# Second and third attention of a four-layer network: two groups of probability transposes placed ahead of the first bank of scores in each tile

## The chip, the cores and the metric

The kernel runs on one core of a Trainium2 chip. The metric is device time in microseconds (us) from launch to end of one execution of the whole program; the median of three executions of the kernel before is 1720.79 us.

The core has five engines that run beside each other, each through its own queue in order: PE (TensorE: matrix products, and transposes as products with an identity), ACT (ScalarE), DVE (VectorE), POOL (GpSimd) and SP (SyncE, DMA issue). They meet by semaphores only. An instruction that waits holds back all that stands behind it in the queue of its engine.

## What is computed

The input `x` is (2, 1024, 256). Four layers follow each other; each adds an attention to `x` and then a feed-forward, both of a layer norm of `x`. Three of the four attentions are ordinary ones, with 16 heads and only 77 keys per batch, and they are alike but for scaling, side factor and mask:

```python
# first attention (side factor, mask)
att = einsum('bhqd,bhkd->bhqk', q, k) / sqrt(64);  att = att * attention_weights
att = softmax(where(attention_mask, -inf, att));   out = einsum(att, v) @ Wo + bo
# second attention (no mask, no biases)
logits = einsum('bthk,bfhk->bhft', k, q); weights = softmax(logits); out = einsum(weights, v, Wo)
# third attention (mask; head size 16)
scores = where(mask, -1e15, q @ k.T / sqrt(16)); out = softmax(scores) @ v @ Wo + bo
```

A fourth attention, of another kind (a tanh sum over 77 text positions), stands between the second and the third with three feed-forwards around it.

## The kernel before

**Folding.** Since there are only 77 keys, `attention(L)` first multiplies the projections into the keys and values. `A` (256 x 1232, 1232 = 16 heads x 77 keys) takes a normalised row of `x` straight to all its scores, `VO` (1232 x 256) takes all probabilities straight to the output. What is left per tile of 128 rows is: layer norm, scores, softmax, transposing the probabilities, product with `VO`. There are 16 tiles. In this document "first", "second" and "third" attention are the three calls of `attention`, with names beginning `a0_`, `a1_`, `a3_`; the names of tiles in the profile leave the digit out. The second runs its tiles from about 565 to 732 us of the span, the third from about 1447 to 1616 us.

**Split products.** `matmul_split` (L271 to L274) makes one product of near full precision from three: high by high (L272), high by low (L273) and low by high (L274), where the low part is what rounding to the fast format left over. Scores are always split. `L.split_out` is true for the second and the third attention only, and there the product with `VO` is split too, so that the transposed probabilities `pT` need a low part `pT_lo`, which DVE works out.

**One tile's way.** The steps of a tile, with engine and line:
- DVE statistics (L761 to L766), POOL `rstd` (L845), DVE `lnx` (L755).
- PE `turn_lnx` (L597): two transposes; ACT `lnT` (L807); DVE `lnT_lo` (L729).
- PE `scores(g)` (L600) for the three banks g = 0, 1, 2: 6, 6 and 4 heads, which is 462, 462 and 308 columns, six products each. In the second attention ACT copies each bank to `sc` (`take_scores`, L797). In the third DVE does, adding the mask (`of_scores`, L709).
- DVE row maximum per head `mx` (L697 or L718); POOL subtracts it (L839); ACT exponential into `pr` (L813); DVE sum (L734) and reciprocal (L738); POOL multiplies (L834), which makes the probabilities (`probs_done`).
- PE `turn(k)` (L628) for k = 0, 1, 2: 4, 4 and 2 transposes of probabilities; ACT `take_pT(k)` (L784, L786); DVE `low(k)` (L682, L684).
- PE `product(k)` for k = 0, 1, 2 (L272 to L274 with `a_VO`): 12, 12 and 6 products; DVE adds the result to `x` (L745).

**Order.** Each engine runs one function per tile step t (`body(t, u)`), written out by hand, through `pipeline(eng, NT, 6, 2, body)` (L58): steps 0 to 5 written out, then a loop on the engine with two steps per pass, then 6 steps written out. Within a step each call works on another tile. While PE turns the probabilities of tile n, it works on the scores of tile n+2 and the transposes of `lnx` of tile n+3; ACT takes the exponential of tile n+1, and DVE the sum of tile n+1. The order in PE's step is the one the change touches (L650 to L659):

```python
scores(0)
turn(0)
turn(1)
scores(1)
turn_lnx()
product(0)
turn(2)
scores(2)
product(1)
product(2)
```

ACT's step is: `take_scores(0)`, `take_pT(0)`, `take_pT(1)`, `take_scores(1)`, `lnT`, exponential, `take_pT(2)`, `take_scores(2)`. `take_scores` does nothing in the first and third attention. DVE's step is: `of_scores(0)`, `low(0)`, `low(1)`, `of_scores(1)`, `lnT_lo`, sum and reciprocal, `low(2)`, `of_scores(2)` with the maximum, addition to `x` and its statistics (L239), `lnx`, statistics. POOL's step is: multiply (L834), subtract (L839), `rstd` (L845).

`turn(0)` waits for `probs_done`; `scores(g)` waits only for the step before it (`lnT_lo`, and the bank taken). No DMA is issued per tile in the second and third attention. A barrier of all engines stands ahead of and behind the tiles.

Of the kernel before, what the change touches and what calls it, by code (L numbers as in the profile page):

```python
# [79 lines left out]
def live(t, lag, n):  # L80

    return not isinstance(t, int) or 0 <= t - lag < n


def has_before(t, k):

    return not isinstance(t, int) or t >= k


def build(nc, d, only=range(8)):  # L90
    ctx = ExitStack()
    with ctx:
# [40 lines left out]
        def bank(i, a=0, n=BANK):  # L133
            return psum[:, i * BANK + a:i * BANK + a + n]
# [173 lines left out]
        def attention(L):  # L308
# [275 lines left out]
            def pe_main(eng):  # L584
# [3 lines left out]
                def body(t, u):  # L588
# [11 lines left out]
                    def scores(g):  # L600
                        if not live(t, 1, NT):
                            return
                        T, i = t - 1, 1 - u
                        b = T // TB
                        if g == 0:
                            eng.wait_ge(s["lnT_lo_taken"], T0 + T + 1)
                        if has_before(T, 1):
                            eng.wait_ge(s["sc_freed"], 3 * (T0 + T - 1) + g + 1)
                        o, h0, h1 = BANKS[g]
                        w = (h1 - h0) * S2  # L610
                        for kt in range(KT):
                            ins = matmul_split(eng, psum[:, o:o + w], lnT[i][:, kt, :], lnT_lo[i][:, kt, :],
                                               A[:, kt, bass.ds(b, 1), h0 * S2:h1 * S2], A_lo[:, kt, bass.ds(b, 1), h0 * S2:h1 * S2],
                                               kt == 0, kt == KT - 1)
                        ins.then_inc(s["sc_ready"], 1)
# [31 lines left out]
                        if k == 2:  # L647
                            ins.then_inc(s["out_ready"], 1)

                    scores(0)  # L650
                    turn(0)
                    turn(1)
                    scores(1)
                    turn_lnx()
                    product(0)
# [2 lines left out]
                    product(1)  # L658
                    product(2)  # L659
                pipeline(eng, NT, 6, 2, body)  # L660
            parts["tensor"].append(pe_main)

# [3 lines left out]
            def dve_main(eng):  # L666
                eng.wait_ge(x_loaded, 16 * B)

                def body(t, u):
# [47 lines left out]
                                eng.wait_ge(s["sc_steps"], SC0 + NSC * T + 1)  # L717
                            eng.tensor_reduce(mx[:, i, :], v, AX, ALU.max).then_inc(s["sc_steps"], 1)  # L718

                    of_scores(0)  # L720
                    low(0)
                    low(1)
                    of_scores(1)
                    if live(t, 2, NT):
# [48 lines left out]
            def act_main(eng):  # L773
                def body(t, u):
                    def take_pT(k):
                        if not live(t, 3, NT):
                            return
                        T, i = t - 3, 1 - u
                        if k == 0 and has_before(T, 2):
                            eng.wait_ge(s["out_ready"], T0 + T - 1)  # L780
                        eng.wait_ge(s["pT_ready"], 3 * (T0 + T) + k + 1)
                        o = (3 + (i + k) % 2) * BANK
                        full = [r for r in PGROUPS[k] if r < NR - 1]
                        ins = eng.activation(pT[i][:, full[0]:full[-1] + 1, :].rearrange("p a n -> p (a n)"), psum[:, o:o + len(full) * P], ACT.Copy)  # L784
                        if k == 2:
                            ins = eng.activation(pT[i][0:lastrows, NR - 1, :], psum[0:lastrows, o + P:o + 2 * P], ACT.Copy)  # L786
                        ins.then_inc(s["pT_taken"], 1)
                    def take_scores(g):

                        if L.mask_value is not None or not live(t, 1, NT):  # L790
                            return
                        T, i = t - 1, 1 - u
                        o, h0, h1 = BANKS[g]
                        if g == 0 and has_before(T, 2):
                            eng.wait_ge(s["exp_done"], T0 + T - 1)
                        eng.wait_ge(s["sc_ready"], 3 * (T0 + T) + g + 1)
                        eng.activation(sc[i][:, h0 * S2:h1 * S2], psum[:, o:o + (h1 - h0) * S2], ACT.Copy).then_inc(s["sc_freed"], 1)  # L797
                    take_scores(0)
                    take_pT(0)
                    take_pT(1)  # L800
                    take_scores(1)
                    if live(t, 0, NT):
                        T, i = t, u
                        eng.wait_ge(s["lnT_ready"], T0 + T + 1)
                        if has_before(T, 2):
                            eng.wait_ge(s["sc_ready"], 3 * (T0 + T - 1))
                        eng.activation(lnT[i][:].rearrange("p a n -> p (a n)"), bank(7, 0, KT * P), ACT.Copy).then_inc(s["lnT_taken"], 1)  # L807
                    if live(t, 2, NT):
                        T, i = t - 2, u
                        eng.wait_ge(s["shifted"], T0 + T + 1)  # L810
                        if has_before(T, 2):
                            eng.wait_ge(s["pT_ready"], 3 * (T0 + T - 1))
                        eng.activation(pr[i][:, 0:HK], sc[i][:], ACT.Exp).then_inc(s["exp_done"], 1)  # L813
                    take_pT(2)
                    take_scores(2)
                pipeline(eng, NT, 6, 2, body)
# [1646 lines left out]
```

## Time and profile before

| | |
|---|---|
| median of three executions | 1720.79 us |
| the three | 1718.42, 1720.79, 1722.74 us |
| the profiled execution, its own time | 1718.23 us |
| its span, first to last instruction | 1716.4 us |
| PE busy | 1455.2 us (85% of the span) |
| DVE busy | 1150.2 us (67%) |
| ACT busy | 752.5 us (44%) |
| POOL busy | 386.2 us (23%) |

The shares are means over stages that differ much. For this change only two stages of some 165 us each count, so the rows to read are those in order of time inside them: start, duration, engine, line, operation, output and inputs, how many were merged, and in square brackets how long the engine had been idle before it and what ended that. A row without brackets started right behind the one before it. Matmul durations overlap (they are pipelined), so the distance from one start to the next is the time that a matmul takes.

### The profile page before, as it was taken

Reading aid. Unit: us, or ns where it says so; the run is one execution under the profiler, and the core shown is the slowest. Engines: PE = TensorE matmul, PEld = TensorE weight load, DVE = VectorE, ACT = ScalarE, POOL = GpSimd, SP = SyncE. Lnnn points to the kernel's source line nnn. Section 1 sums busy time; section 2 is a strip of 40 time slices with the busy share of each in tenths; the row PEclk is TensorE's granted clock in tenths of the full one; section 3 lists DMA queues with packets and bytes.
Section 4 is the critical chain, followed back from the end, with each engine's and each line's share of the span. In section 5 each row is a group of like instructions: output and inputs, shape, how many; then the busy total and the mean of one; then the engine's idle time right before and its main releaser. Section 6 shows DMA issues by size and latency. Waiting matters only on the chain.

```text
span 1716.4 us, 23484 instructions
## 1 busy us (share of the span) xinstructions
PE 1455.2 (85%) x7932; PEld 1107.0 (64%) x7932; DVE 1150.2 (67%) x2348; ACT 752.5 (44%) x1172; POOL 386.2 (23%) x255
## 2 busy tenths in 40 slices
PE   6888877999998799877879998998997976888555
PEld 6676766888877688865335555655655864778523
DVE  4688868656666588723665757656645656899786
ACT  1222234222222344422987986876872103323284
POOL 1244435322221355410010000000000001555302
PEclk9899988999998899989899999999998998999876
DMA  7421201000000200040000000000000010000001
GB/s 241 148 72 37 69 19 80 1 1 0 0 0 1 73 1 0 0 177 0 1 1 1 1 1 1 0 1 1 1 1 1 1 53 1 1 0 0 1 0 49
DMA packets 33380, 44.47 MB, mean 26 GB/s; under 512 B 11779, under 2 KB 29317, under 8 KB 30742
## 3 DMA queue, kind: packets, MB, share of 16 engines
q1 hardware_dynamic: 33302, 43.44, 7.7%
q8 instruction: 47, 0.77, 0.2%
q14 instruction: 31, 0.25, 0.0%
HBM read 41.34 MB, written 2.10 MB: 25 GB/s over the span
## 4 chain that ended last, share of the span: by engine, by line
PE 40%; issue 24%; DVE 22%; ACT 7%; POOL 5%; DVEq 1%; POOLq 0%; DMA 0%; ACTq 0%; SPq 0%
PE psum L272 7%; PE psum L274 6%; PE psum L273 6%; PE psum L1643 4%; PE psum L1692 4%; POOL f_h_lo L1202 3%; PE psum L1622 3%; DVE a_sm L734 2%; DVE a_sc L715 2%; PE psum L646 2%; PE psum L486 2%; PE psum L478 1%; PE psum L628 1%; ACT a_ring L1733 1%; ACT a_pr L813 1%
## 5 line engine op out<-in xcount | busy, mean ns | idle before, releaser
L1740 ACT ACTIVATE a_ring<-a_fT,a_txt 128x512 f32<-128x512 f32 x306 | 194.2, 712 | 2.8 <-PE psum L1643 2.8
L1923 DVE TENSOR_SCALAR a_ring<-a_fT,a_txt 128x512 f32<-128x512 f32 x310 | 128.7, 482 | 86.6 <-PE psum L1643 86.3
L1733 ACT ACTIVATE a_ring<-a_ring 128x2048 f32<-128x2048 f32 (+1 forms) x80 | 146.9, 1854 | 33.2 <-DVE a_ring L1923 32.8
L1643 PE MATMUL psum<-a_ring,a_wide 128*32 128x512 f32 x1232 | 153.6, 602 | 8.3 <-ACT a_ring L1733 5.8
L784 ACT ACTIVATE a_pT<-psum 128x512 fp32r<-128x512 f32 (+1 forms) x144 | 65.7, 490 | 210.9 <-PE psum L628 210.8
L834 POOL TENSOR_TENSOR a_pr<-a_pr,a_rs 128x1232 f32<-128x1232 f32 x48 | 108.0, 2250 | 167.4 <-DVE a_rs L738 167.4
L1789 POOL TENSOR_TENSOR rstd<-ve,mhalf 128x4 f32<-128x4 f32 x12 | 13.0, 1084 | 550.8 <-DVE ve L1878 550.8
L839 POOL TENSOR_TENSOR a_sc<-a_sc,a_mx 128x1232 f32<-128x1232 f32 x48 | 108.7, 2264 | 63.1 <-DVE a_mx L718 55.9
L1692 PE MATMUL psum<-f_wd,m_h 128*128 128x256 f32 x512 | 121.0, 379 | 0.3 <-DVE x L2003 0.2
L272 PE MATMUL psum<-a_A,a_lnT 128*128 (+2 forms) x288 | 116.6, 405 | 4.9 <-DVE a_lnT_lo L729 4.8
L272 PE MATMUL psum<-a_VO,a_pT 128*128 (+1 forms) x320 | 94.6, 296 | 30.4 <-DVE a_pT_lo L682 29.7
L1692 PEld LDWEIGHTS psum<-f_wd,m_h 128*128 128x128 f32 x512 | 96.8, 189 | 16.3 <-issue 0.6
L273 PE MATMUL psum<-a_A_lo,a_lnT 128*128 (+2 forms) x288 | 104.2, 362 | 0.0
L274 PE MATMUL psum<-a_A,a_lnT_lo 128*128 (+2 forms) x288 | 104.1, 361 | 0.0
L1202 POOL TENSOR_TENSOR f_h_lo<-f_h,f_h_hi 128x512 fp32r<-128x512 f32 x48 | 63.7, 1326 | 171.8 <-ACT f_h_hi L1170 171.8
L272 PE MATMUL psum<-m_lnT,f_wg_hi 128*128 128x512 f32 x192 | 91.3, 476 | 6.7 <-DVE m_lnT_lo L1892 4.2
L1643 PEld LDWEIGHTS psum<-a_ring,a_wide 128*32 128x32 f32 x1232 | 33.6, 109 | 91.9 <-issue 62.1
L1181 ACT ACTIVATE f_th<-psum 128x512 f32<-128x512 f32 x48 | 28.7, 598 | 144.8 <-PE psum L274 144.6
L273 PE MATMUL psum<-a_VO_lo,a_pT 128*128 (+1 forms) x320 | 90.3, 282 | 0.0
L274 PE MATMUL psum<-a_VO,a_pT_lo 128*128 (+1 forms) x320 | 90.2, 282 | 0.0
L646 PE MATMUL psum<-a_VO,a_pT 128*128 (+3 forms) x320 | 85.9, 421 | 2.5 <-DVE x L745 2.1
L272 PEld LDWEIGHTS psum<-a_VO,a_pT 128*128 128x128 f32 x320 | 61.1, 191 | 37.7 <-issue 27.4
(316 smaller groups left out, 3682.8 us busy)
## 6 DMA issues: line engine op xcount, KB each, us to landing
a_fs<-in_fside SPq DMA_DIRECT2D x8, 1232.0 KB, 6.4
a_mk<-in_mask SPq DMA_DIRECT2D x4, 616.0 KB, 8.5
a_wk<-in_a_Wk SPq DMA_DIRECT2D x2, 1024.0 KB, 4.9
a_wv<-in_a_Wv SPq DMA_DIRECT2D x2, 1024.0 KB, 7.0
a_wqT<-in_a_WqT SPq DMA_DIRECT2D x2, 1024.0 KB, 9.0
a_wo<-in_a_Wo SPq DMA_DIRECT2D x2, 1024.0 KB, 10.8
x<-in_x SPq DMA_DIRECT2D x2, 1024.0 KB, 13.6
f_wg<-in_f_wg SPq DMA_DIRECT2D x1, 2048.0 KB, 8.3
```

What stands on the lines that cost most here:

```text
L272: eng.matmul(out, w_hi, v_hi, start=start, stop=False, skip_group_check=True)
L273: eng.matmul(out, w_hi, v_lo, start=False, stop=False, skip_group_check=True)
L274: return eng.matmul(out, w_lo, v_hi, start=False, stop=stop, skip_group_check=True)
L646: ins = eng.matmul(bank(5 + i, 0, D), pT[i][0:rows, r, :], v, start=r == 0, stop=r == NR - 1)
L834: eng.tensor_tensor(v, v, rs[:, i, :].unsqueeze(2).broadcast_to([P, H, S2]), ALU.mult).then_inc(s["probs_done"], 1)
L839: eng.tensor_tensor(v, v, mx[:, i, :].unsqueeze(2).broadcast_to([P, H, S2]), ALU.subtract).then_inc(s["shifted"], 1)
L1202: eng.tensor_tensor(h_lo[m % 4][:], h[m % 2][:], h_hi[m % 4][:].bitcast(F32), ALU.subtract).then_inc(lo_done, 1)
L1643: ins = eng.matmul(bank(RHO)[32 * q:32 * q + 32], wide[:, e, 31 - r:63 - r], ring[i % RING][:, q, :], start=k == 0, stop=r == last and e = ...
L1692: ins = eng.matmul(bank(O0 + q // 2, D * (q % 2), D), h[j % 4][:, P * q:P * q + P], d3[:, k, :], start=k % 2 == 0 and q % 2 == 0, stop=k % ...
L1733: eng.activation(to[:, 0:len(ts), :], to[:, 0:len(ts), :], ACT.Tanh).then_inc(tanh_done, 1)
L1740: ins = eng.activation(to[:, q, :], fT[c % 2][:, e, :], ACT.Tanh, bias=txt[:, e, col:col + 1])
L1923: ins = eng.tensor_scalar(ring[i % RING][:, q, :], fT[c % 2][:, e, :], txt[:, e, col:col + 1], None, ALU.add)
```

## The change

In PE's step `turn(0)` and `turn(1)` come ahead of `scores(0)` where `L.split_out` is true, that is in the second and the third attention. On DVE `low(0)` changes places with `of_scores(0)` under the same condition; `of_scores(0)` does something in the third alone. On ACT `take_scores(0)` moves behind both `take_pT`, which touches the second attention alone. Nothing is added or removed, and no semaphore's count changes.

```diff
@@ pe_main
-                    scores(0)
-                    turn(0)
-                    turn(1)
+                    if L.split_out:
+                        turn(0)
+                        turn(1)
+                        scores(0)
+                    else:
+                        scores(0)
+                        turn(0)
+                        turn(1)
                     scores(1)
                     turn_lnx()
                     product(0)
@@ dve_main
-                    of_scores(0)
-                    low(0)
+                    if L.split_out:
+                        low(0)
+                        of_scores(0)
+                    else:
+                        of_scores(0)
+                        low(0)
                     low(1)
                     of_scores(1)
@@ act_main
-                    take_scores(0)
                     take_pT(0)
                     take_pT(1)
+                    take_scores(0)
                     take_scores(1)
```

PE, the beginning of a step in the second attention, before. `a_A` with `a_lnT` are scores, `a_pr` the probabilities that are transposed, `a_lnx` the normalised rows, `a_VO` with `a_pT` the product:

```order
L272 MATMUL psum<-a_A,a_lnT_164 128x462
L273 MATMUL psum<-a_A_lo,a_lnT_164 128x462
L274 MATMUL psum<-a_A,a_lnT_lo_166 128x462
L628 MATMUL psum<-ident,a_pr_170 128x128 x8
L272 MATMUL psum<-a_A,a_lnT_164 128x462
...
L274 MATMUL psum<-a_A,a_lnT_lo_166 128x462
L597 MATMUL psum<-ident,a_lnx_161 128x128 x2
L272 MATMUL psum<-a_VO,a_pT_172 128x256
```

and now:

```order
L274 MATMUL psum<-a_VO,a_pT_lo_173 128x256
L628 MATMUL psum<-ident,a_pr_170 128x128 x8
L272 MATMUL psum<-a_A,a_lnT_164 128x462
...
L274 MATMUL psum<-a_A,a_lnT_lo_166 128x462
L597 MATMUL psum<-ident,a_lnx_161 128x128 x2
L272 MATMUL psum<-a_VO,a_pT_172 128x256
```

The eight transposes of probabilities stood between the two first banks of scores (six products each); now they come right behind the last product of the step before, and all twelve products of scores stand behind them.

ACT, one step of the second attention, before. `a_sc` are scores taken from PSUM, `a_pr` the exponential:

```order
L797 ACTIVATE a_sc_168<-psum 128x462
L784 ACTIVATE a_pT_172<-psum 128x512 x2
L797 ACTIVATE a_sc_168<-psum 128x462
L807 ACTIVATE a_lnT_163<-psum 128x256
L813 ACTIVATE a_pr_169<-a_sc_167 128x1232
```

and now:

```order
L792 ACTIVATE a_pT_172<-psum 128x512 x2
L805 ACTIVATE a_sc_168<-psum 128x462 x2
L815 ACTIVATE a_lnT_163<-psum 128x256
L821 ACTIVATE a_pr_169<-a_sc_167 128x1232
L792 ACTIVATE a_pT_172<-psum 128x128
```

(The lines of the changed kernel are 5 to 8 higher here.) Both copies of scores now stand directly ahead of `lnT` and the exponential.

DVE, one step of the third attention, before. `a_sc` with `a_ma` is the masked copy of a bank of scores, `a_sm` the sum:

```order
L709 TENSOR_TENSOR a_sc_274<-psum,a_ma_257 128x462
L682 TENSOR_TENSOR a_pT_lo_280<-psum,a_pT_278 128x512 x2
L709 TENSOR_TENSOR a_sc_274<-psum,a_ma_257 128x462
L729 TENSOR_TENSOR a_lnT_lo_271<-psum,a_lnT_269 128x256
L734 TENSOR_REDUCE a_sm<-a_pr_275 128x16
```

and now:

```order
L687 TENSOR_TENSOR a_pT_lo_280<-psum,a_pT_278 128x512
L714 TENSOR_TENSOR a_sc_274<-psum,a_ma_257 128x462
L687 TENSOR_TENSOR a_pT_lo_280<-psum,a_pT_278 128x512
L714 TENSOR_TENSOR a_sc_274<-psum,a_ma_257 128x462
L737 TENSOR_TENSOR a_lnT_lo_271<-psum,a_lnT_269 128x256
```

The first half of `pT_lo` now comes one operation earlier; the second half, the sum and all behind them keep their places.

## Rows read from the trace of the kernel before

**Rows 1.** PE in order of time, second attention, one step and the tail.

```profile
642.18 0.38 PE L272 MATMUL psum<-a_A,a_lnT 128*128 x1
...
643.45 1.04 PE L628 MATMUL psum<-ident,a_pr 128*128 128x128 f32 x8
644.24 0.46 PE L272 MATMUL psum<-a_A,a_lnT 128*128 x1
...
645.59 0.38 PE L597 MATMUL psum<-ident,a_lnx 128*128 128x128 f32 x2
646.38 0.38 PE L272 MATMUL psum<-a_VO,a_pT 128*128 x1 [0.41 <-DVE a_pT_lo L682]
...
716.45 1.09 PE L628 MATMUL psum<-ident,a_pr 128*128 128x128 f32 x8 [1.02 <-POOL a_pr L834]
```

**Rows 2.** ACT in order of time, the same step.

```profile
646.24 0.38 ACT L807 ACTIVATE a_lnT<-psum 128x256 fp32r<-128x256 f32 x1
646.51 1.24 ACT L813 ACTIVATE a_pr<-a_sc 128x1232 f32<-128x1232 f32 x1
```

**Rows 3.** DVE in order of time, this step and the next.

```profile
647.78 1.44 DVE L734 TENSOR_REDUCE a_sm<-a_pr 128x16 f32<-128x1232 f32 x1 [0.60 <-ACT a_pr L813]
...
652.01 2.19 DVE L755 TENSOR_SCALAR a_lnx<-x,mv,rstd 128x256 f32 x1
...
655.38 1.29 DVE L682 TENSOR_TENSOR a_pT_lo<-psum,a_pT 128x512 fp32r<-128x512 f32 x2 [0.45 <-issue]
...
656.91 1.43 DVE L734 TENSOR_REDUCE a_sm<-a_pr 128x16 f32<-128x1232 f32 x1
```

**Rows 4.** POOL in order of time, second attention.

```profile
594.58 2.25 POOL L834 TENSOR_TENSOR a_pr<-a_pr,a_rs 128x1232 f32<-128x1232 f32 x1 [4.89 <-DVE a_rs L738]
...
649.58 2.25 POOL L834 TENSOR_TENSOR a_pr<-a_pr,a_rs 128x1232 f32<-128x1232 f32 x1 [3.49 <-DVE a_rs L738]
651.79 2.25 POOL L839 TENSOR_TENSOR a_sc<-a_sc,a_mx 128x1232 f32<-128x1232 f32 x1
...
658.71 2.25 POOL L834 TENSOR_TENSOR a_pr<-a_pr,a_rs 128x1232 f32<-128x1232 f32 x1 [3.15 <-DVE a_rs L738]
...
705.77 2.25 POOL L834 TENSOR_TENSOR a_pr<-a_pr,a_rs 128x1232 f32<-128x1232 f32 x1 [4.96 <-DVE a_rs L738]
...
714.14 2.25 POOL L834 TENSOR_TENSOR a_pr<-a_pr,a_rs 128x1232 f32<-128x1232 f32 x1 [3.91 <-DVE a_rs L738]
```

**Rows 5.** Stretches: length; busy PE, PEld, DVE, ACT, POOL; granted clock, DMA share, GB/s.

```profile
724.00:728.00 4.00, 2.96 (x18) 2.72 (x19) 1.29 (x2) 1.09 (x2) 0.00 (x0) 0.82 0.00 0
...
1468.00:1470.00 2.00, 2.00 (x8) 1.68 (x7) 1.01 (x2) 0.00 (x0) 0.06 (x1) 0.50 0.03 8
```

**Rows 6.** POOL in order of time, third attention.

```profile
1473.43 2.25 POOL L834 TENSOR_TENSOR a_pr<-a_pr,a_rs 128x1232 f32<-128x1232 f32 x1 [5.37 <-DVE a_rs L738]
...
1482.00 2.25 POOL L834 TENSOR_TENSOR a_pr<-a_pr,a_rs 128x1232 f32<-128x1232 f32 x1 [3.52 <-DVE a_rs L738]
...
1522.49 2.25 POOL L834 TENSOR_TENSOR a_pr<-a_pr,a_rs 128x1232 f32<-128x1232 f32 x1 [4.35 <-DVE a_rs L738]
...
1582.60 2.25 POOL L834 TENSOR_TENSOR a_pr<-a_pr,a_rs 128x1232 f32<-128x1232 f32 x1 [3.89 <-DVE a_rs L738]
...
1591.64 2.25 POOL L834 TENSOR_TENSOR a_pr<-a_pr,a_rs 128x1232 f32<-128x1232 f32 x1 [4.57 <-DVE a_rs L738]
```

**Rows 7.** PE in order of time, third attention, one row of a step.

```profile
1527.73 0.38 PE L597 MATMUL psum<-ident,a_lnx 128*128 128x128 f32 x2
```

**Rows 8.** ACT in order of time, the same step.

```profile
1528.52 1.22 ACT L813 ACTIVATE a_pr<-a_sc 128x1232 f32<-128x1232 f32 x1
```

**Rows 9.** DVE in order of time, the same step.

```profile
1527.93 0.64 DVE L709 TENSOR_TENSOR a_sc<-psum,a_ma 128x462 f32<-128x462 f32 x1
1528.49 1.28 DVE L682 TENSOR_TENSOR a_pT_lo<-psum,a_pT 128x512 fp32r<-128x512 f32 x2
...
1530.56 1.43 DVE L734 TENSOR_REDUCE a_sm<-a_pr 128x16 f32<-128x1232 f32 x1
```

## The prediction

> **What bounds the kernel now.** I read the page for the two stages that the change touches, and then these stages in order of time, engine by engine. They make some 165 us each of 1716.4. Number the tiles by n and let P(n) be the start of POOL's multiplication (L834) that makes the probabilities of tile n. The distance from one P to the next is the pace of a stage.
>
> In the second attention P(1) is at 594.58 and P(13) at 705.77 [rows 4]: 111.19 us for 12 tiles, 9.27 each. The reader should see two paths from P(n) to P(n+1).
>
> The first runs over DVE and POOL alone. POOL multiplies, and subtracts directly behind it (649.58, 651.79) until 654.04; DVE's `lnx` (L755) began at 652.01 and ends at 654.20 [rows 3, 4]; statistics, `low(0)` at 655.38, and the sum at 656.91, which waited for nothing, lead to the next multiplication at 658.71 [rows 3, 4]. That is 9.13 us, 0.45 of them the gap at the head of DVE's loop [rows 3], so 8.68 in the other step of each pass.
>
> The second runs over PE and ACT. PE begins its step at 642.18, has `turn_lnx` at 645.59, ACT follows with `lnT` at 646.24 and the exponential at 646.51, and DVE's sum starts at 647.78 after 0.60 us of waiting for it [rows 1 to 3]; the multiplication follows at 649.58 [rows 4]. PE does not wait for POOL here: `scores(0)` fills the time until the probabilities are there, and PE waits only at `product(0)`, for DVE's `low(0)` (0.41 us) [rows 1].
>
> **The change part by part.**
>
> *PE, second attention, steady tiles.* From the head of PE's step to `turn_lnx` there are 3.41 us in either order: `scores(0)` 1.27, eight transposes 0.79, `scores(1)` 1.35 [rows 1]. What changes is when the head may start. It was free of POOL; now it is `turn(0)`, which needs the multiplication of its own tile. That lasts 2.25 us [rows 4], and where PE did wait for it, the transposes started at 716.45, 0.06 behind its end at 714.14 + 2.25 = 716.39 [rows 1, 4]. There the eight transposes took 1.09 instead of 1.04 [rows 1], so I add 0.05. All scores and `turn_lnx`, which used to go on behind the multiplication's back, now stand behind this wait, and with them ACT's `lnT` and its exponential, for which the next multiplication waits. This closes a loop over all four engines: 2.31 (multiplication and its signal) + 3.46 (PE) + 0.92 (`turn_lnx` to exponential, 645.59 to 646.51) + 1.27 (exponential to sum) + 1.80 (sum, reciprocal, signal: 647.78 to 649.58) [rows 1 to 4] = 9.76 us. No P(n+1) can come sooner than 9.76 after P(n) as long as a tile has scores and `turn_lnx`, n = 0 to 12. It is longer than the path over DVE and POOL (9.13 and 8.68), so it sets the pace. Twelve tiles: 12 x 9.76 = 117.12, less 111.19, is **+5.9 us**. Without the 0.05 it is +5.3.
>
> *Its end.* From P(13) to P(14) there are scores but no `lnT`, 0.27 us on ACT (646.24 to 646.51) [rows 2]: 9.76 - 0.27 = 9.49 against 8.37 (705.77 to 714.14) [rows 4], **+1.1**. Behind that no tile has scores, and nothing changes.
>
> *Its beginning.* PE has nothing to do while the very first probabilities are made, and comes back at half clock. `scores(0)` used to lie ahead of this gap and now lies behind it. At full clock it costs its 1.27 us [rows 1], at half clock about twice that, 2.5; the third attention's beginning shows a granted clock of 0.50, 1.2 GHz, from 1468 to 1470 [rows 5]. These are the ends; PE is back at full clock soon, and part of what stood at half clock moves out of it, so I take **+1.5**, for each of the two stages.
>
> *ACT.* `take_scores(0)` moves behind both `take_pT`. It used to run beside PE's transposes and now runs beside `scores(1)` (1.35 us), which ends behind it: nothing. If this cover failed, the exponential would be one copy later per tile, at the least the 0.38 of `lnT` [rows 2], +5 or more over 13 tiles.
>
> *DVE and PE, third attention.* There DVE also copies the scores, which makes the path over DVE and POOL longer, and the sum does not wait for the exponential: P at 1522.49, exponential at 1528.52 for 1.22 us, thus until 1529.74, sum at 1530.56 [rows 6, 8, 9]. `turn_lnx` to exponential is 0.79 (1527.73 to 1528.52) [rows 7, 8]. Behind the wait for POOL it starts at 1522.49 + 2.31 + 3.46 + 0.79 = 1529.05 and ends at 1530.27, 0.29 before DVE asks. The steady tiles stay as they are: **0**. That `low(0)` comes 0.56 us earlier (1528.49 - 1527.93) [rows 9] lets `product(0)` start earlier, but PE then waits for POOL at the next head; `of_scores(0)` is only swapped with it and the sum stands where it stood. If the 0.29 were missing and 0.3 more, ten tiles would add 3.
>
> *Third attention, ramps.* The four-engine loop is here 2.31 + 3.46 + 0.79 + 1.27 + 1.80 = 9.63 us. Two distances are shorter than that although their tiles have scores and `turn_lnx`: P(1) to P(2), 1473.43 to 1482.00, 8.57; P(12) to P(13), 1582.60 to 1591.64, 9.04 [rows 6]. They grow by 1.06 and 0.59. P(13) to P(14) has scores that DVE must copy before its sum; between nothing and 1.1, as in the second attention, I take 0.5. With 1.5 at the beginning: **+3.65**.
>
> *Rule and row on the shared port.* `lnx` took 2.19 us and ended 0.16 behind POOL's subtraction [rows 3, 4], so DVE was held until POOL had finished. The Trainium skill, "SBUF — State Buffer", section "SBUF: two separate sides", says that VectorE and GpSimd share one port pair as an exclusive lock and whoever starts first keeps it for the whole instruction. By that rule the hold stays, since POOL's two operations still run without a gap ahead of `lnx`, and this is what I assume for the third attention's path over DVE and POOL, hence the 0 of its steady tiles; if `lnx` were free there instead, the path would shrink below 9.63 and the loop would rule there too, with a gain against now.
>
> **Sum.** 5.9 + 1.1 + 1.5 + 3.65 = 12.2 us. The profiled execution took 1718.23 us, 2.6 below the median of the three runs; its own time would become 1730.4, and on the median 1720.79 + 12.2 = **1733.0 us**. The bounds of the unknown terms are 1.27 and 2.5 for each beginning (-0.5 to +2.0 together), 0 and 0.05 for the transposes (-0.7), 0 and 1.1 for the last ramp (-0.5 to +0.6), 0 and 3 for the missing 0.29: +10.5 to +17.8, or 1731.3 to 1738.6.
>
> **The rivals.**
>
> *Only the ramps pay.* If PE reached the head of its step later than POOL's end anyway, the steady tiles would cost nothing; then only 1.1 + 1.5 + 3.65 stay, some +6, 1727.0, and 1725 where the ramps too are smaller than taken. For it: at 642.18 PE came to its head just as a multiplication ended. Against it: the head can't start ahead of POOL's end, however late PE comes, so 9.76 is a floor for each single tile, and the tiles now take 9.27.
>
> *The clock falls.* PE gets a second wait per tile. Where PE was busy 2.96 of 4 us the granted clock fell to 0.82 on average (724 to 728) [rows 5]. PE's work per tile is at most 8.9 us (9.27 less a wait of 0.41 as in [rows 1]); of 9.76 it is 91%, so I don't expect a fall. If the clock fell once in every third tile, each fall would double part of PE's 3.41 us, about 1.5 to 3.4 us each; four to eight falls over both stages add 6 to 27: 1739 to 1760. The Trainium skill, "TensorE: Matmul & The Clock Gate", section "A second HAM failure mode: psum-queue depth-cycling", reports a kernel in which frequent short idles between groups of matmuls made the clock swing; by that rule this rival would come true in the steady tiles too; in the trace before, the row that shows a fall with PE partly busy is from the tail, where the scores are missing.
>
> *Faster: `low(0)` sets the pace.* If PE's products, released by `low(0)`, were what the third attention waits for, `low(0)` 0.56 earlier would give 0.56 per steady tile, 11 x 0.56 = 6.2 us, and if in the second attention the earlier `take_pT` covered the wait for POOL: 1714.6. For it: PE does wait for `low(0)` [rows 1]. It decides where DVE's sum waits for the exponential; in the third attention it does not [rows 9], and in the second `low(0)` is not late because of `pT` but behind `lnx` on DVE.
>
> **How the numbers follow.** A difference of 0.3% (5.2 us) is about what a measurement of this kernel tells from none. Forecast 0.76; only the ramps 0.12 (half of it within 0.3%, the rest just above); the clock falls 0.07; faster or equal through `low(0)` 0.05, of which 0.03 faster by over 0.3%. So faster 0.03, same 0.10, slower 0.87. The range takes in the bounds above, most of the ramp case at its low end and the noise of a median: 1725 to 1739.
>
> **What would show it.** In the second attention all distances from P(1) to P(13) are 9.7 to 9.8 us; PE waits 9.76 - 8.86 = 0.9 us or more per tile, most of it for POOL at `turn(0)`; and DVE's sum waits for the exponential in every tile: DVE is there 7.33 behind P (656.91 - 649.58) or 0.45 sooner, the exponential has ended 7.96 behind P, so by 0.6 to 1.1. In the third the steady distances stay as they are, and PE waits for POOL at the head there too, while its waits for `low(0)` shrink. Wrong would be: PE at `turn(0)` without a wait; a granted clock below 1.00 inside the steady tiles; the sum waiting for the exponential in the third attention; or distances under 9.7 in the second.

## The result, and the profile after

| | before | changed |
|---|---|---|
| median | 1719.82 us (1718.42 to 1722.74, 4 executions) | 1734.19 us (1733.0 to 1740.34, 4 executions) |
| profiled execution, span | 1718.23, 1716.4 us | 1733.0, 1731.2 us |

The ratio is 1.0089 [1.0074, 1.0105]: slower, by 14.4 us between medians and 14.8 between spans. The forecast was 1733.0, with a range of 1725 to 1739. A second series of the changed kernel gave 1735.35 against 1720.46, ratio 1.0084 [1.007, 1.0098] (`e13_changed_again`).

The sums of busy time hardly moved. From the page of the changed kernel, busy time by engine and the chain that ended last:

```profile
PE 1459.6 (84%) x7932; PEld 1109.9 (64%) x7932; DVE 1153.1 (67%) x2348; ACT 754.0 (44%) x1172; POOL 385.9 (22%) x255
...
PE 36%; issue 26%; DVE 21%; POOL 8%; ACT 7%; DVEq 1%; POOLq 0%; DMA 0%; ACTq 0%; SPq 0%
```

PE is busy 4 us longer than before and POOL not at all, so most of the time went into waits. The one line of PE that the change moves shows them: idle time of PE ahead of the transposes of probabilities (L628) inside the second attention, in us and times, by what ended it, of the changed kernel:

```profile
  POOL a_pr L842: 19.6, 16
```

and of the kernel before:

```profile
  POOL a_pr L834: 6.1, 3
```

Now PE waits there for POOL in each of the 16 tiles, where before it did so only at the beginning and in the tail.

**The steady tiles of the second attention.** POOL in order of time, changed kernel (the line of the multiplication is L842 now):

```profile
645.76 2.25 POOL L842 TENSOR_TENSOR a_pr<-a_pr,a_rs 128x1232 f32<-128x1232 f32 x1 [3.85 <-DVE a_rs L746]
...
655.59 2.25 POOL L842 TENSOR_TENSOR a_pr<-a_pr,a_rs 128x1232 f32<-128x1232 f32 x1 [3.77 <-DVE a_rs L746]
657.80 2.25 POOL L847 TENSOR_TENSOR a_sc<-a_sc,a_mx 128x1232 f32<-128x1232 f32 x1
...
665.43 2.25 POOL L842 TENSOR_TENSOR a_pr<-a_pr,a_rs 128x1232 f32<-128x1232 f32 x1 [3.85 <-DVE a_rs L746]
```

PE in order of time:

```profile
648.15 1.09 PE L628 MATMUL psum<-ident,a_pr 128*128 128x128 f32 x8 [0.68 <-POOL a_pr L842]
...
657.98 1.09 PE L628 MATMUL psum<-ident,a_pr 128*128 128x128 f32 x8 [1.03 <-POOL a_pr L842]
658.82 0.46 PE L272 MATMUL psum<-a_A,a_lnT 128*128 x1
...
661.44 0.38 PE L597 MATMUL psum<-ident,a_lnx 128*128 128x128 f32 x2
662.36 0.38 PE L272 MATMUL psum<-a_VO,a_pT 128*128 x1 [0.54 <-DVE a_pT_lo L687]
```

ACT in order of time:

```profile
661.64 0.56 ACT L805 ACTIVATE a_sc<-psum 128x462 f32<-128x462 f32 x1 [0.71 <-PE psum L274]
662.09 0.38 ACT L815 ACTIVATE a_lnT<-psum 128x256 fp32r<-128x256 f32 x1
662.35 1.24 ACT L821 ACTIVATE a_pr<-a_sc 128x1232 f32<-128x1232 f32 x1
```

DVE in order of time:

```profile
658.02 2.18 DVE L763 TENSOR_SCALAR a_lnx<-x,mv,rstd 128x256 f32 x1
...
661.39 1.29 DVE L687 TENSOR_TENSOR a_pT_lo<-psum,a_pT 128x512 fp32r<-128x512 f32 x2 [0.45 <-issue]
662.60 0.42 DVE L737 TENSOR_TENSOR a_lnT_lo<-psum,a_lnT 128x256 fp32r<-128x256 f32 x1
663.62 1.44 DVE L742 TENSOR_REDUCE a_sm<-a_pr 128x16 f32<-128x1232 f32 x1 [0.59 <-ACT a_pr L821]
```

The loop can be walked in these rows. Multiplication at 655.59, PE's head at 657.98 (2.39 later), `turn_lnx` at 661.44 (3.46), exponential at 662.35 (0.91), sum at 663.62 (1.27), next multiplication at 665.43 (1.81): 9.84 us. Each link waits for the one before it, and DVE stands idle for 0.59 us ahead of its sum, which the kernel before had in full only in every second step [rows 3]. `lnx` lasts 2.18 and ends 0.15 behind POOL's subtraction: it is held as before.

**The balance.** Distances from the starts of POOL's multiplication, P(n) as in the prediction:

| us | before | changed | difference | forecast |
|---|---|---|---|---|
| second: P(0) to P(1) | 9.90 | 11.04 | +1.14 | +1.5 |
| second: P(1) to P(13) | 111.19 | 117.87 | +6.68 | +5.9 |
| second: P(13) to P(14) | 8.37 | 9.47 | +1.10 | +1.1 |
| third: P(0) to P(1) | 10.38 | 11.97 | +1.59 | +1.5 |
| third: P(1) to P(2), P(12) to P(13), P(13) to P(14) | 25.49 | 27.52 | +2.03 | +2.15 |
| third: P(2) to P(12) | 100.60 | 99.81 | -0.79 | 0 |
| third: P(15) to the end | 109.32 | 110.17 | +0.85 | 0 |
| start to P(0) of the second; P(15) to P(0) of the third | 1326.03 | 1328.23 | +2.20 | 0 |

The last line is work that the change does not touch. In the traces of these kernels and their variants its two parts take 584.7 to 590.2 and 739.0 to 744.3 us, so its 2.2 are not put down to the change. But the medians differ by 14.4 and, in the second series, by 14.9 us, so some 2 us are missing there too, and whether they belong to the change stays open. The two stages and the tail together are 12.6 us longer; the forecast was 12.2.

### The profile page after: what moved, and what is told of

Its sections match the earlier page's. It is cut to its first block, busy times and chain, and to the rows that moved or that the text cites. A ratio compares the mean times of both kernels' runs of the same rounds, so it can differ in the third digit from the quotient of the medians.

```text
span 1731.2 us, 23504 instructions
## 1 busy us (share of the span) xinstructions
PE 1459.6 (84%) x7932; PEld 1109.9 (64%) x7932; DVE 1153.1 (67%) x2348; ACT 754.0 (44%) x1172; POOL 385.9 (22%) x255
## 4 chain that ended last, share of the span: by engine, by line
PE 36%; issue 26%; DVE 21%; POOL 8%; ACT 7%; DVEq 1%; POOLq 0%; DMA 0%; ACTq 0%; SPq 0%
PE psum L272 5%; PE psum L274 5%; PE psum L273 5%; PE psum L1651 4%; PE psum L1700 4%; POOL a_pr L842 3%; POOL f_h_lo L1210 3%; PE psum L1630 3%; DVE a_sm L742 2%; DVE a_sc L720 2%; PE psum L486 2%; PE psum L646 2%; ACT a_ring L1741 2%; PE psum L628 1%; PE psum L478 1%
## 5 line engine op out<-in xcount | busy, mean ns | idle before, releaser
L842 POOL TENSOR_TENSOR a_pr<-a_pr,a_rs 128x1232 f32<-128x1232 f32 x48 | 108.0, 2249 | 179.7 <-DVE a_rs L746 179.7
L628 PE MATMUL psum<-ident,a_pr 128*128 128x128 f32 x480 | 73.1, 285 | 44.9 <-POOL a_pr L842 44.8
L628 PEld LDWEIGHTS psum<-ident,a_pr 128*128 128x128 f32 x480 | 57.0, 146 | 55.9 <-POOL a_pr L842 30.1
```

Source lines behind the costliest of these rows:

```text
L628: ins = eng.transpose(psum[0:rows, o:o + P], pr[i][:, P * r:P * r + rows], ident[:])
L842: eng.tensor_tensor(v, v, rs[:, i, :].unsqueeze(2).broadcast_to([P, H, S2]), ALU.mult).then_inc(s["probs_done"], 1)
```

## The experiments

The theory is that of the prediction: PE's head waits for POOL's multiplication, and everything queued behind it (scores, `turn_lnx`, and through ACT the exponential) joins a loop of four engines. The rivals are that the swap on ACT or on DVE is to blame, that only the ramps pay, or that the clock falls.

**One stage at a time.** The changed kernel with the new order on PE and DVE in the second attention alone:

```diff
-                    if L.split_out:
+                    if L.split_out and L.mask_value is None:
```

On DVE `low(0)` is also put back behind `of_scores(0)` in the else branch, which the third attention now takes. (In the changed kernel this branch holds `of_scores(0)` alone, without the `low(0)` that the excerpt in the section on the change shows; only the first attention takes it there, where `low(0)` does nothing.)

> The new order in the second attention alone (PE and ACT); the third as before. Four-engine loop (theory): P(0) to P(15) of the second attention stays at 145.9 us as in the changed kernel, against 137.0 before, so +8.9 us, pace 9.83; the third goes back to 144.0. In all +9 us, and up to +11 if the 3.05 us that the changed kernel spends more outside both stages come with PE's new code. Rival (only the ramps pay): +2 to +3.

Measured: 1729.78 us, ratio 1.0064 [1.0047, 1.0081] against 1718.91. P(0) to P(15) of the second attention is 146.15 us (before 137.02, changed 145.94), of the third 144.09 (before 144.03). Of the 10.9 us between the medians 9.1 lie in the second attention.

And in the third alone (`is not None` in place of `is None` on PE, ACT's order put back; on DVE the swap stays in both, but in the second `of_scores(0)` does nothing):

> The new order in the third attention alone (PE and DVE); the second as before. Theory: its steady tiles are held by the path over DVE and POOL, so only ramps pay: P(0) to P(15) 146.9 against 144.0, +2.8 us. If the wait for POOL costs per tile there too: +6 or more.

Measured: 1724.83 us, ratio 1.0036 [1.0024, 1.0049]. The second attention takes 137.98 and the third 146.86, to the hundredth what the changed kernel takes. (The second is 0.96 longer than before in its first two distances, 10.40 and 9.04 instead of 9.90 and 8.52, where PE stayed longer at half clock; see below.) The two stages are independent, and by the stages some three quarters of the loss is the second's.

**One engine at a time.** PE's new order alone, DVE and ACT as before:

> PE's order new in both attentions, ACT and DVE as before. Theory: the wait for POOL is what costs, and ACT, which now must take the first bank before it may take the transposed probabilities, gets later as well: its two copies (2 x 0.54) follow the first bank, the second bank is taken 0.26 later than it could be, exponential 0.26 later, pace of the second attention 9.83 + 0.26 = 10.09, in all +3 us on the changed kernel, +18 on before. Rival (the swap on ACT and DVE is what costs): close to before, at most +3.

```diff
@@ dve_main
-                    if L.split_out:
+                    if False:
                         low(0)
                         of_scores(0)
                     else:
                         of_scores(0)
+                        low(0)
@@ act_main
+                    take_scores(0)
                     take_pT(0)
                     take_pT(1)
-                    take_scores(0)
```

Measured: 1733.2 us, ratio 1.0085 [1.0068, 1.0102]: the whole loss comes with PE's order alone. Forecast were some 3 us above the changed kernel. The medians do not show them (1733.2 against 1734.19), but the stages do: 148.46 and 148.18 us against 145.94 and 146.86, with the untouched work shorter by 2.3 and the tail by 1.1 in this trace. The steady tiles of the second take 9.99. Here ACT shows what its swap was for. ACT in order of time:

```profile
651.99 0.56 ACT L806 ACTIVATE a_sc<-psum 128x462 f32<-128x462 f32 x1 [4.65 <-PE psum L274]
652.44 1.08 ACT L793 ACTIVATE a_pT<-psum 128x512 fp32r<-128x512 f32 x2
653.40 0.58 ACT L806 ACTIVATE a_sc<-psum 128x462 f32<-128x462 f32 x1
653.83 0.42 ACT L816 ACTIVATE a_lnT<-psum 128x256 fp32r<-128x256 f32 x1
654.09 1.27 ACT L822 ACTIVATE a_pr<-a_sc 128x1232 f32<-128x1232 f32 x1
```

The copy of scores waits 4.65 us for PE's twelve products while `pT` has long been ready behind it, so the copies bunch up and the exponential starts 1.04 behind `turn_lnx` (653.05) instead of 0.91. That is 0.13 more; the distance is 0.15 longer. In the third attention the steady distances are the old ones, 9.86 and 10.33.

DVE's and ACT's new order alone (PE's condition replaced by `if False`):

> PE as before, the swaps on ACT and DVE kept. Theory: no cost, -1 to +1 us; the third attention's steady tiles may be 0.05 to 0.12 shorter, as the changed kernel has them, because the first half of pT_lo comes earlier. Rival (these swaps cost): +5 or more. Rival (low(0) sets the pace): -5.

Measured: 1718.04 us, ratio 0.9992 [0.9983, 1.0002], no difference. The third attention's steady distances are 9.80 and 10.21, as in the changed kernel, and not 9.86 and 10.33. So the 0.8 us that its steady tiles gained come from DVE's swap. DVE in order of time in the changed kernel, third attention:

```profile
1531.37 0.69 DVE L687 TENSOR_TENSOR a_pT_lo<-psum,a_pT 128x512 fp32r<-128x512 f32 x1 [0.43 <-issue]
1531.97 0.63 DVE L714 TENSOR_TENSOR a_sc<-psum,a_ma 128x462 f32<-128x462 f32 x1
...
1533.99 1.43 DVE L742 TENSOR_REDUCE a_sm<-a_pr 128x16 f32<-128x1232 f32 x1
```

The gap at the head of DVE's loop is 0.43 with `low(0)` first. With the masked copy first it is 0.55, in a step of the kernel before:

```profile
1538.26 0.64 DVE L709 TENSOR_TENSOR a_sc<-psum,a_ma 128x462 f32<-128x462 f32 x1 [0.55 <-PE psum L274]
```

The 0.12 between them are the 0.12 by which the longer distance shrinks; the shorter one, which holds no head of the loop, shrinks by 0.06, and that is not explained. The row names PE as what ended the gap, but in `e3_pe_only`, with the same order on DVE, the same gap of 0.55 stands there as "issue". That the gap is the cause is read from the rows; the run shows only that the swap is.

**Where the loop is made.** PE's new order in the ten tile steps of the engine's loop alone, the old order in the twelve written-out ones:

```diff
-                    if L.split_out:
+                    if L.split_out and not isinstance(t, int):
```

> Changed kernel, but PE has the new order only in the ten steps of its loop (tiles 3 to 12 of the probabilities), the old one in the written-out steps. Theory: the cost goes with the steps. Second attention: distances 0 to 2 back to 9.9, 8.5, 8.7, the ten of the loop at 9.83, the next back to 8.4, P(0) to P(15) 141.4 us, half of the 8.9 gone; third attention 144.0 to 144.5. In all -7 us on the changed kernel. Rival (the beginning is not what the order changes): distances as in the changed kernel.

Measured: 1723.19 us, ratio 1.0025 [1.0012, 1.0038]. P(0) to P(15) of the second is 141.28 against the 141.4 of the forecast, with 9.79, 8.52, 8.71 and 8.33 at the ends as before, and 9.80 to 9.91 in between. Ramps and steady tiles are separate costs, and both are paid. The third attention is back at 143.89 (P(12) to P(13), the last step of the loop, stays at 9.68, against which stand the 0.8 of DVE's swap), and the tail at 109.37.

**Taking a link out of the loop.** If the exponential waits for `turn_lnx` only because it stands behind `lnT` in ACT's queue, moving it ahead takes part of the loop away. The changed kernel with ACT's second attention reordered (only the calls are shown; in the kernel they stand under `L.split_out and L.mask_value is None`):

```diff
                     take_scores(0)
-                    take_scores(1)
-                    take_lnT()
-                    exponential()
+                    exponential()
+                    take_scores(1)
+                    take_lnT()
```

> Changed kernel; in the second attention ACT takes the exponential ahead of the second bank of scores. Four-engine loop (theory): the exponential no longer stands behind turn_lnx; what is left of the loop goes through lnT and lnT_lo, which DVE makes ahead of its sum, and the second bank is taken 0.35 us later: 2.39 (multiplication, signal as measured in the changed kernel) + 3.46 + 0.65 + 0.35 + 0.51 + 0.33 + 1.80 = 9.49 per tile instead of 9.83, -4 us on the changed kernel. Rival (the pace is PE's own work and its waits, or the clock): no change.

Measured: 1727.63 us, ratio 1.0038 [1.0025, 1.0051]. The steady distance falls from 9.83 to 9.43, where 9.49 was forecast. DVE in order of time shows what is late next:

```profile
664.97 0.43 DVE L737 TENSOR_TENSOR a_lnT_lo<-psum,a_lnT 128x256 fp32r<-128x256 f32 x1 [0.23 <-ACT a_lnT L812]
665.30 1.43 DVE L742 TENSOR_REDUCE a_sm<-a_pr 128x16 f32<-128x1232 f32 x1
```

The exponential (662.89 for 1.23) is done at 664.12, but the sum now stands behind `lnT_lo` in DVE's queue, and that one waits for `turn_lnx` in turn. The prediction left this wait out. Already in the changed kernel `lnT_lo` waits some 0.33 for ACT's `lnT` in every second step of the loop. DVE in order of time, changed kernel:

```profile
652.76 0.42 DVE L737 TENSOR_TENSOR a_lnT_lo<-psum,a_lnT 128x256 fp32r<-128x256 f32 x1 [0.33 <-ACT a_lnT L815]
```

So the same step once more on DVE, sum and reciprocal ahead of `lnT_lo` (calls only, under the same condition):

```diff
-                    lnT_low()
-                    sums()
+                    sums()
+                    lnT_low()
```

> As the run before, and DVE makes the sum ahead of lnT_lo, so that nothing behind the wait for POOL stands ahead of the next multiplication. Theory: the loop is cut, the pace falls to what DVE with POOL (9.13 and 8.68, less 0.33) and PE's work (8.5) allow, 8.7 to 8.9 per tile, 12 x 1.0 = -12 us and some more in the ramps against the changed kernel: at or below the kernel before, 0 to -5. Rival (a wait of PE costs wherever it is): PE still waits for POOL at its head, pace 9.5 or more.

Measured: 1720.69 us (12 executions, 1718.67 to 1727.04), ratio 1.001 [0.9999, 1.0021]. P(0) to P(15) of the second is 133.65 us, 12.3 less than in the changed kernel and 3.4 less than before, with PE's new order untouched. The loss of the steady tiles is gone although PE still has `turn(0)` first; in the steady tiles PE now comes to its head some 0.3 us behind POOL's end and does not wait there. The mean distance of the ten tiles from P(3) is 9.00, where 8.7 to 8.9 was forecast. What keeps this kernel from being a gain is the third attention, left as changed (146.81, +2.8), and the tail (110.4, +1.1).

Both edits on the kernel before, with PE's old order:

> Kernel before, in the second attention exponential and sum early in the same way, PE's order untouched. Theory: here the exponential held the sum in seven of twelve tiles by 0.6 us; pace 8.6 to 8.8 instead of 9.27, -5 to -7 us on the kernel before, and it differs little from the changed kernel with the same edit (within 3 us), since the wait for POOL no longer counts. Rival (the new order costs by itself): the changed kernel with this edit stays 9 us behind this one.

Measured: 1713.04 us (1711.78 to 1714.86), ratio 0.9961 [0.9948, 0.9974]: faster than both kernels, by 7.0 us against the 1719.99 of its series and by some 21 against the changed kernel. POOL in order of time:

```profile
638.76 2.25 POOL L851 TENSOR_TENSOR a_pr<-a_pr,a_rs 128x1232 f32<-128x1232 f32 x1 [2.81 <-DVE a_rs L740]
641.50 2.25 POOL L856 TENSOR_TENSOR a_sc<-a_sc,a_mx 128x1232 f32<-128x1232 f32 x1 [0.48 <-DVE a_mx L697]
...
647.67 2.25 POOL L851 TENSOR_TENSOR a_pr<-a_pr,a_rs 128x1232 f32<-128x1232 f32 x1 [2.32 <-DVE a_rs L740]
```

and DVE:

```profile
642.23 1.67 DVE L763 TENSOR_SCALAR a_lnx<-x,mv,rstd 128x256 f32 x1
...
645.88 1.43 DVE L736 TENSOR_REDUCE a_sm<-a_pr 128x16 f32<-128x1232 f32 x1
647.34 0.25 DVE L740 RECIPROCAL a_rs<-a_sm 128x16 f32<-128x16 f32 x1
647.51 0.36 DVE L730 TENSOR_TENSOR a_lnT_lo<-psum,a_lnT 128x256 fp32r<-128x256 f32 x1
```

The sum waits for nothing, and `lnT_lo`, which nobody needs before the next step's scores, comes behind it. The distance is 8.91 here (638.76 to 647.67) and 9.01 in the mean of the ten tiles from P(3), against 9.40 before. `lnx` still ends 0.15 behind POOL's subtraction. With this edit on both, the stage takes 133.65 with the new order and 131.18 with the old, and 1.96 of the 2.47 between them are P(0) to P(1) (10.19 and 8.23). In the medians the two differ by 7.7 us, of which the traces place 2.5 here, 2.8 in the third attention and 1.1 in the tail; the rest stays without a place. The trace of `e9_after_exp_sum_early` is of an execution at 1726.93, one of four out of twelve above 1725; in it the untouched stretch between P(15) and the third attention took 744.29 against 740.39. The forecast was a difference within 3 us; that holds for the stage, not for the medians.

**The multiplication by itself.** If POOL's multiplication is a link, halving it must shorten the changed kernel more than the one before. In the second attention it handles 8 of 16 heads; the other half of the probabilities stays unnormalised. On the changed kernel (only the arguments of the call, which stands under the condition of the second attention):

```diff
-v, v, rs[:, i, :].unsqueeze(2).broadcast_to([P, H, S2])
+v[:, 0:8, :], v[:, 0:8, :], rs[:, i, 0:8].unsqueeze(2).broadcast_to([P, 8, S2])
```

> Changed kernel; in the second attention POOL multiplies only 8 of the 16 heads (the other heads' probabilities stay unnormalised), so the operation falls from 2.25 to about 1.17 us. Four-engine loop (theory): the multiplication stands in the loop once per tile, so the pace falls by all of it, 9.83 - 1.08 = 8.75, -13 us on the changed kernel. Rival (PE's wait for POOL is mere idling, the pace is set elsewhere): less than half of that.

And the same on the kernel before:

> Kernel before with the same half multiplication in the second attention. Theory: here the multiplication stands in the loop once per two tiles (18.84 us for two, through low(0) and product(0)), so the pace falls by half of 1.08, steady 9.43 to 8.89, -6 to -7 us on the kernel before; the two kernels then lie within 2 us of each other in this stage. Rival (once per tile here as well): pace 8.35, -13 us.

Measured: 1724.89 us, ratio 1.003 [1.0019, 1.004], and 1714.31, ratio 0.9971 [0.9961, 0.9982]. The multiplication takes 1.22 instead of 2.25. Over the ten tiles from n = 3 the changed kernel's distance falls from 9.84 to 9.14, the other's from 9.40 to 9.14: the difference of their steady tiles is gone. PE's head no longer waits in the loop. PE in order of time, changed kernel with half the multiplication:

```profile
652.41 1.04 PE L628 MATMUL psum<-ident,a_pr 128*128 128x128 f32 x8
...
657.26 0.38 PE L272 MATMUL psum<-a_VO,a_pT 128*128 x1 [1.07 <-DVE a_pT_lo L687]
```

Of the 1.03 us taken off, the changed kernel gains 0.70 per tile and the other 0.26; forecast were 1.08 (8.75) and half of that (8.89), so both forecasts missed, and something else holds both at 9.14. PE's wait for `low(0)` has grown to 1.07, which hints at the way over DVE; it was not tested. Nor does the edit touch the four-engine loop alone: POOL's subtraction no longer follows the multiplication at once but waits for the maximum, and `lnx`, held behind it, takes 1.65 to 1.67 instead of 2.18. So these two runs agree with the loop, but the ones that cut it open are the stronger evidence.

**The same kernels again.**

> The kernel before, unchanged, profiled once more. P(0) to P(15) within 0.5 us of 137.0 and 144.0. The stretches around (584.7 to P(0), 741.4 between, 109.3 behind): if the 3.05 us that the changed kernel spends there come from its code, they stay as in the first trace within 0.5; if they vary from one execution to the next, some of them lie 1 to 5 us off.

Measured: 1719.28 us, ratio 0.9999 [0.999, 1.0008]; its stages are within 0.2 us of those of the kernel before, and the untouched stretches within 0.6 (585.3 and 741.3).

> The changed kernel, unchanged, profiled and timed once more. P(0) to P(15) within 0.5 us of 145.9 and 146.9, if both stages follow their loops. Around them the first trace had 585.8 to P(0), 742.4 between and 110.2 behind, 3.05 us above the kernel before. If that belongs to the program they return within 0.3 each and the time is again +15; if it belongs to the execution, some lie off and the time is nearer to +12.

Measured: 1735.35 us. All distances of the second attention from P(1) on are those of the changed kernel, within 0.06, but P(0) to P(1) is 12.53 instead of 11.04. The untouched stretches take 588.5 and 744.2 us, 2.7 and 1.7 more than in the first trace of the same program, so they vary by the execution; the median is 14.9 above the other kernel's all the same.

## Why the prediction was right, and where its terms were off

**The four-engine loop** (forecast +5.9, 9.76 per tile): right in mechanism. PE waits for POOL at every head, DVE's sum for the exponential in every tile (0.56 to 0.70; forecast 0.6 to 1.1, but in the steps without a gap on DVE 0.33 of it is the wait of `lnT_lo`), the loop can be opened on ACT and DVE (two edits, -12.3) and shortened on POOL. Measured were 9.73 to 9.89 per tile and +6.68. The term that was mis-sized is "multiplication and its signal", 2.31. The 0.06 of the signal came from a written-out step, and there it holds: PE's head at 608.88 is 0.06 behind 606.57 + 2.25, with distances of 9.73. In the engine's loop it is 0.14, 648.15 against 645.76 + 2.25. POOL and PE in order of time, written-out step of the changed kernel:

```profile
606.57 2.25 POOL L842 TENSOR_TENSOR a_pr<-a_pr,a_rs 128x1232 f32<-128x1232 f32 x1 [4.73 <-DVE a_rs L746]
```

```profile
608.88 1.09 PE L628 MATMUL psum<-ident,a_pr 128*128 128x128 f32 x8 [1.02 <-POOL a_pr L842]
```

Ten tiles of the loop at 0.08 are the 0.8 that were missing. The 0.05 of the longer transposes was right: they take 1.09 wherever PE waited.

**Its end** (+1.1): right, +1.10.

**Its beginning** (+1.5 each, bounds 1.27 and 2.5): +1.14 and +1.59, so the second attention's lies just under its lower bound. How long the half clock lasts decides it. Stretches of the changed kernel; length; busy PE, PEld, DVE, ACT, POOL; granted clock:

```profile
588.00:590.00 2.00, 1.91 (x9) 1.91 (x10) 0.98 (x6) 0.60 (x1) 2.00 (x2) 0.50 0.00 0
590.00:592.00 2.00, 2.00 (x9) 1.79 (x8) 1.26 (x2) 0.74 (x2) 0.80 (x2) 0.77 0.03 8
```

and of the same kernel in the second series:

```profile
592.00:594.00 2.00, 2.00 (x8) 1.84 (x7) 1.24 (x2) 1.17 (x2) 1.53 (x2) 0.50 0.00 0
594.00:596.00 2.00, 2.00 (x6) 1.73 (x6) 0.15 (x1) 0.56 (x1) 0.00 (x0) 0.50 0.04 8
```

There PE came back at 590.82 and stayed at 1.2 GHz until some 596.8, so that eleven of the twelve products of scores went at half speed, where in the first trace it was three. The old order had both lengths too. In the kernel before, P(0) to P(1) took 9.90 with a half clock of some 3 us; in `e2_third_only`, with the old order in this attention, PE came back at 591.24, and the distance was 10.40:

```profile
594.00:596.00 2.00, 2.00 (x8) 1.68 (x8) 0.57 (x1) 0.45 (x1) 0.00 (x0) 0.50 0.04 8
```

With a short half clock the new order thus costs 1.1 us (11.04 against 9.90), with a long one 2.1 (12.53 against 10.40), and which of the two comes was luck for the forecast.

**ACT's swap** (0): right, and by `e3_pe_only` against the changed kernel it saves 0.15 per tile once PE's order is new. **Third attention, steady tiles** (0): -0.8. The mechanism held, since the sum waits for nothing there, but the swap of `low(0)` and `of_scores(0)` was priced at nothing and goes with a shorter gap at the head of DVE's loop. Why the gap is longer with `of_scores(0)` first was not taken apart. The slack of the exponential is thinner than the 0.29 of the forecast: in the shorter step the exponential ends 0.15 before the sum. As forecast, PE waits for POOL at its head there (0.94 us), and its waits for `low(0)` shrink, from 1.35 and 1.8 to 0.5 in one step and none in the other. ACT and DVE in order of time:

```profile
1542.42 1.23 ACT L821 ACTIVATE a_pr<-a_sc 128x1232 f32<-128x1232 f32 x1
```

```profile
1543.80 1.43 DVE L742 TENSOR_REDUCE a_sm<-a_pr 128x16 f32<-128x1232 f32 x1
```

**Third attention, ramps** (+1.06, +0.59, +0.5): +0.95, +0.64, +0.44.

**The shared port**: the hold stayed, as assumed. The prediction gives the rule for all of VectorE's operations; the section "SBUF: two separate sides" of "SBUF — State Buffer" in the Trainium skill has it for those in a two-port mode or with two inputs in SBUF. Which of these `lnx` is, no run here shows; that it ends 0.15 behind POOL's subtraction the rows show.

**The rivals.** Only the ramps pay: refuted by the steady 9.83 and by `e7_loop_only`, which pays in the steady tiles without the ramps. Faster through `low(0)`: there is a gain, but of 0.8 instead of 6.2. The clock falls: not in the steady tiles, where PE pauses for POOL at its head (0.61 to 1.10 us) and again at `product(0)`, and the granted clock stays full, as in

```profile
640.00:660.00 20.00, 17.55 (x124) 16.00 (x123) 17.49 (x31) 9.02 (x19) 10.36 (x7) 1.00 0.00 0
```

By the Trainium skill, "TensorE: Matmul & The Clock Gate", section "A second HAM failure mode: psum-queue depth-cycling", frequent short idles made the clock of one kernel swing; here two pauses in every 9.8 us (1.03 and 0.54 in the step shown above) did not. In one small place the rival did come true, which the prediction had at 0: the third attention's tail. Changed kernel:

```profile
1605.00:1625.00 20.00, 16.24 (x118) 14.54 (x116) 14.10 (x28) 6.15 (x12) 11.16 (x5) 1.00 0.00 1
1625.00:1627.00 2.00, 1.26 (x6) 1.26 (x7) 1.28 (x2) 0.45 (x1) 0.00 (x0) 0.54 0.01 4
1627.00:1629.00 2.00, 2.00 (x11) 2.00 (x11) 0.00 (x0) 0.00 (x0) 0.00 (x0) 0.50 0.00 0
```

and before, at the same place of the work:

```profile
1591.00:1611.00 20.00, 17.09 (x128) 15.57 (x126) 14.48 (x28) 6.05 (x13) 11.17 (x5) 1.00 0.00 1
1611.00:1613.00 2.00, 1.21 (x10) 1.21 (x11) 1.29 (x2) 0.50 (x2) 0.00 (x0) 1.00 0.02 4
1613.00:1615.00 2.00, 2.00 (x20) 2.00 (x19) 0.78 (x3) 0.44 (x2) 0.00 (x0) 1.00 0.00 0
```

Most of the last tile's products go at half speed (11 rather than 20 in the last two us shown), PE ends 11.25 us behind P(15) instead of 8.50, and 0.85 of the 2.75 reach the end of the program. The tail is 110.2 or more in the traces of the changed kernel and of the variants that keep its PE and DVE orders in the third attention, and 109.4 or less in all others, so the fall goes with the two orders together. What in them brings it stays open. In the 20 us ahead of the two shown, PE was busy 16.24 us in the changed kernel and 17.09 before; but `e3_pe_only`, with DVE's old order, had 16.07 at the same place, the same waits behind it, and no fall:

```profile
1606.60:1626.60 20.00, 16.07 (x116) 14.20 (x114) 13.42 (x25) 6.22 (x12) 10.72 (x5) 1.00 0.00 1
1626.60:1628.60 2.00, 1.33 (x11) 1.33 (x12) 1.22 (x2) 0.38 (x1) 0.00 (x0) 1.00 0.01 4
```

**The sum** of 12.2 came out 0.4 us under the 12.6 of the stages and the tail. That closeness is in part luck: +0.8 in the second attention's steady tiles and -0.8 in the third's cancel, and the tail's +0.85 was not in it. The time of 1733.0 came out 1.2 under the median, and that is luck too: the difference of the medians is 14.4, 2.2 more than forecast, but the forecast started from 1720.79, 1.0 above the 1719.82 of the comparison.

## What to carry to other kernels

An instruction put first in an engine's step brings its wait with it, and all that stands behind it in that queue joins the loop of that wait. Before moving one forward, name what is behind it, follow it over the other engines until it comes back, and add up the loop. That sum is a floor for the pace: here 9.76 was forecast and 9.84 measured, against 9.27 in the mean before. Where the pace is longer already, as in most tiles of the third attention, the loop costs nothing.

The same sum read the other way finds gains: what the next round waits for (here exponential and sum) belongs ahead of what nobody needs soon (`lnT`, `lnT_lo`). That was worth 12.3 us in the stage with the new order of PE, and made a kernel of 1713.04 us out of the old one.

## What the runs showed of the hardware

The way from POOL's end to PE's waiting transposes took 0.06 us in written-out steps and 0.14 in the engine's loop. The gap at the head of DVE's loop was 0.43 to 0.46 or 0.55 to 0.58 us, depending on which operation stood first. At the beginnings of both attentions, after idles of 3.8 to 5.9 us, PE came back at 1.2 GHz in every trace of the two kernels, for some 3 us in one execution and for 6 in another of the same kernel, which moved one distance by 1.5 us. Near the end, two waits of 1.0 and 1.3 us were followed by a fall of the clock in one pair of orders and not in the others, with the same waits in both.
